# An attention and convolution kernel on Trainium2: quarter 1 of an upsampling begun earlier, edge columns on ScalarE, casts and a load of the next image moved, outer loop written out

## The chip, the cores and the metric

The kernel runs on one core of one Trainium2 chip. The metric is the device time of one execution in microseconds (us), as the median of three runs. PE is TensorE (its weight loads are PEld), DVE is VectorE, ACT is ScalarE, POOL is GpSimd, SP is SyncE, which here only issues DMAs.

## What is computed

The input `x` is (4, 256, 64, 64): four images. Layer 0 is dense attention over the 4096 pixels of each image. Layer 1 splits the channels: the low branch (first 128 channels) makes queries, keys and values by 3x3 convolutions at full size, the high branch makes them at half size (32x32), both go through channel attention with 8 heads, and the high result is upsampled by two.

```python
x = _L0_conv_ref(...)      # softmax(q^T k) over 4096 pixels, times v, plus x
# layer 1
v_h = conv2d(x2, wv2, bv2, stride=2, pad=1) * BNS
attn_h = channel_attn(q_h, k_h, v_h, temperature)
attn_l = channel_attn(q_l, k_l, v_l, temperature)
attn_h = upsample2x_align(attn_h)      # linear in y, then in x
attn = jnp.concatenate([attn_h, attn_l], axis=1)
return conv2d(attn, w_out, b_out)      # 1x1
```

## The kernel before

Every engine has one hand-written program, and these are ordered only by semaphores. Each program has an outer loop over the four images: `pe.Fori(0, B)` (L600), `act.Fori(0, B)` (L880), `dve.Fori(0, B)` (L1292), on POOL one written-out image and then `pool.Fori(1, B)` (L1576), on SP `sp.Fori(0, B - 1)` (L317). Fori is a loop that the engine itself runs with registers and a branch. Inside lie two more: over chunk pairs of the projection, and over the query groups of the attention (L621 on PE). Everything else of an image stands written out once. Every matrix product is made of three matmuls on high and low parts (`three`, L339 to L341), so each result is stored as a high part (ACT, rounded) and a low part (DVE, a subtraction, `sub`, L963).

Image b ends as follows. PE runs the last half-size value convolution (`half_conv`, 9 taps of 3 matmuls each) with two `gram` products of the high branch placed between its taps (L677 to L682). The second gram starts a chain of small DVE and ACT steps, `chain(b, 1, step)`: norms, the softmax of the attention matrix, then `fold_weights` (PE, L591) that multiplies it into the output weights, whose high and low parts `fold` are made by ACT (L841) and DVE (L963, which counts `f_lo`). The values are not multiplied by the attention matrix: they are upsampled (attention over channels and upsampling over pixels commute), and the output is computed from folded weights. `output(q, s, low)` is one bank of 512 pixels of quarter q, its low branch first and its high branch on top of it. There are 32 such calls an image.

The upsampling is done by DVE in four quarters. For a quarter, `up_across` makes the difference of neighbouring columns, copies the two edge columns (L1222) and multiplies by two tables (L1224, L1225), `up_across_add` adds (L1232, L1234). `up_down` takes the difference of rows (L1242) and one product (L1250), `up_down_add` the other product (L1256) and two sums (L1258, L1260). Each step waits for the steps before it by the counter `up_d`. Then ACT makes the high part (`up_high`, L942) and DVE the low part (`up_lo_quarter`, L963), which counts `up_l`; PE waits for `up_l` before the high calls of that quarter. Quarter 0 is done long before. Quarters 1 to 3 need the second half of the values, which ACT takes out of PSUM by `evac` (L722).

For each finished bank ACT writes the staging buffer (L954), which needs that the store of the same slot one quarter before has landed (`out_dma`). SP issues the stores (`store`, L293) and the loads of image b+1 (`load`, L278) in one order: four stores of quarter 0, a wait for `up_l` of quarter 1 (the loads overwrite its input), two loads, twelve stores, six more loads. POOL casts the first two chunks of the new image (`x_hi`, L1392) as soon as they are loaded, DVE makes their low parts (`x_split`, L963), and PE begins `project` (L379, L384) with them. ACT copies queries and keys out of PSUM (L737).

## Time and profile before

| | us |
|---|---|
| median of three runs | 2921.38 |
| lowest and highest | 2921.34, 2922.35 |
| the profiled execution | 2920.33 |
| its span in the trace | 2918.5 |
| mean granted TensorE clock | 0.99 |
| PE busy | 2846.3 (98%) |
| DVE busy | 2098.7 (72%) |
| ACT busy | 1548.7 (53%) |
| POOL busy | 539.1 (18%) |

Times in a timeline are microseconds from the start of the span. PE's matmuls overlap, and their ends are modelled, so its pace is read from the distance of their starts: 0.23 to 0.25 us for one of 512 columns. An image takes 727 us; image 0 ends at about 734, and the same stretch comes again at 1461, 2188 and 2915.

### The profile page before, as it was taken

The page shows a single profiled execution, that of the slowest core. Times are in us where ns is not written, and L with a number is a line of the kernel's source. Part 1 is how long each engine was busy: PE and PEld are TensorE (multiplying, and loading weights), DVE is VectorE, ACT ScalarE, POOL GpSimd, SP SyncE. Part 2 cuts the span into 40 slices and gives each one's busy share as a digit, 9 for nine tenths or more (in the row PEclk, how much of TensorE's full clock was granted, in tenths as well). Part 3 has the DMA queues.
Part 4 walks back from the last instruction along what each step waited for, and adds up shares of the span by engine and source line. Part 5 has one row for each costly group of instructions (what it writes and reads, how often), then busy time and mean ns, then how long its engine had stood idle before and what let it go on. Part 6 is the DMA issues. An engine that isn't in the chain of part 4 may idle for free.

```text
span 2918.5 us, 58871 instructions
## 1 busy us (share of the span) xinstructions
PE 2846.3 (98%) x20372; PEld 2653.5 (91%) x20372; DVE 2098.7 (72%) x3594; ACT 1548.7 (53%) x2771; POOL 539.1 (18%) x738
## 2 busy tenths in 40 slices
PE   7999999999899999999989999999998999999999
PEld 6999999997799999999779999999977999999997
DVE  7777777687777777767777777766777777776676
ACT  5555555534555555553455555555345555555534
POOL 3353002260200000235020000113502000011350
PEclk9999999999999999999999999999999999999999
DMA  2200000101200000010120000001011000000101
GB/s 85 76 8 8 0 0 0 56 1 48 70 1 0 0 0 0 0 56 2 51 66 1 0 0 0 0 0 56 2 62 56 1 0 0 0 0 0 56 1 59
DMA packets 22783, 60.05 MB, mean 21 GB/s; under 512 B 1890, under 2 KB 4196, under 8 KB 21348
## 3 DMA queue, kind: packets, MB, share of 16 engines
q1 hardware_dynamic: 22628, 58.14, 5.7%
q8 instruction: 78, 1.28, 0.2%
q14 instruction: 77, 0.63, 0.1%
HBM read 37.36 MB, written 20.77 MB: 20 GB/s over the span
## 4 chain that ended last, share of the span: by engine, by line
PE 88%; DVE 5%; issue 4%; ACT 1%; DMA 1%; DVEq 0%; SPq 0%; ACTq 0%; POOL 0%; POOLq 0%
PE ps L427 17%; PE ps L429 17%; PE ps L428 16%; PE ps L351 8%; PE ps L358 7%; PE ps L339 7%; PE ps L341 6%; PE ps L340 6%; DVE mx L993 1%; PE ps L469 1%; PE ps L345 1%; PE ps L364 1%; DVE vlo L963 1%; PE ps L413 1%; DMA out<-stage 0%
## 5 line engine op out<-in xcount | busy, mean ns | idle before, releaser
L427 PE MATMUL ps<-vhi,ring 128*128 128x258 f32 x4096 | 1161.1, 283 | 2.0 <-DVE stage L1061 1.1
L963 DVE TENSOR_TENSOR ring<-ps,ring 128x512 fp32r<-128x512 f32 x1084 | 739.7, 682 | 585.1 <-ACT ps L817 567.3
L429 PE MATMUL ps<-vhi,ring 128*128 128x258 f32 x4096 | 1157.4, 283 | 0.0
L428 PE MATMUL ps<-vlo,ring 128*128 128x256 f32 x4096 | 1153.2, 282 | 0.0
L816 ACT ACTIVATE ring<-ps 128x512 fp32r<-128x512 f32 x1024 | 612.8, 598 | 846.7 <-PE ps L351 846.7
L428 PEld LDWEIGHTS ps<-vlo,ring 128*128 128x128 f32 x4096 | 776.2, 189 | 44.7
L427 PEld LDWEIGHTS ps<-vhi,ring 128*128 128x128 f32 x4096 | 777.0, 190 | 37.7 <-DVE stage L1061 7.8
L429 PEld LDWEIGHTS ps<-vhi,ring 128*128 128x128 f32 x4096 | 776.6, 190 | 0.0
L817 ACT ACTIVATE ps<-ps 128x512 f32<-128x512 f32 x1024 | 607.2, 593 | 0.0
L987 DVE TENSOR_REDUCE mx<-ps 128x1 f32<-128x512 f32 x896 | 591.0, 680 | 0.8 <-PE ps L358 0.6
L351 PE MATMUL ps<-qk 128*128 (+1 forms) x1024 | 414.0, 405 | 8.6 <-DVE ring L963 6.2
L358 PE MATMUL ps<-qk,qmax 96*128 96x512 f32 x896 | 318.7, 396 | 0.0
L1398 POOL CAST qmax<-qk 96x512 fp32r (+1 forms) x28 | 17.2, 613 | 1382.5 <-PE ps L413 1357.2
L351 PEld LDWEIGHTS ps<-qk 128*128 128x128 f32 x1024 | 195.4, 191 | 22.9 <-DVE ring L963 9.1
L339 PE MATMUL ps<-whi,qk 128*128 128x256 f32 x576 | 168.9, 293 | 0.0
L341 PE MATMUL ps<-whi,qk 128*128 128x256 f32 x576 | 161.8, 281 | 0.0
L340 PE MATMUL ps<-wlo,qk 128*128 128x256 f32 x576 | 161.6, 281 | 0.0
L358 PEld LDWEIGHTS ps<-qk,qmax 96*128 96x128 f32 x896 | 154.2, 189 | 0.0
L339 PE MATMUL ps<-vhi 128*128 128x512 f32 (+1 forms) x240 | 99.8, 416 | 13.3 <-DVE vlo L963 13.3
L339 PEld LDWEIGHTS ps<-whi,qk 128*128 128x128 f32 x576 | 108.5, 188 | 4.5
L340 PEld LDWEIGHTS ps<-wlo,qk 128*128 128x128 f32 x576 | 108.6, 189 | 0.2
L341 PEld LDWEIGHTS ps<-whi,qk 128*128 128x128 f32 x576 | 108.3, 188 | 0.0
(232 smaller groups left out, 3918.8 us busy)
## 6 DMA issues: line engine op xcount, KB each, us to landing
image<-x SPq DMA_DIRECT2D x32, 512.0 KB, 4.6
out<-stage SPq DMA_DIRECT2D x64, 256.0 KB, 2.4
vhi<-d_store SPq DMA_DIRECT2D x4, 1952.0 KB, 8.4
vlo<-d_store SPq DMA_DIRECT2D x4, 1952.0 KB, 12.7
stage<-weights SPq DMA_DIRECT2D x4, 488.0 KB, 4.0
d_store<-whi SPq DMA_DIRECT2D x1, 1952.0 KB, 6.1
d_store<-wlo SPq DMA_DIRECT2D x1, 1952.0 KB, 12.4
stage<-weights SPq DMA_DIRECT2D x6, 288.0 KB, 3.0
```

The source lines that it names most:

```text
L339: pe.matmul(o, w_hi_ap, x_hi_ap, start=start, stop=False)
L340: pe.matmul(o, w_hi_ap, x_lo_ap, start=False, stop=False)
L341: return pe.matmul(o, w_lo_ap, x_hi_ap, start=False, stop=stop)
L351: pe.matmul(ps[:, 4 + t % 2, :], k_st[:, t * P:(t + 1) * P], q_st[:, bass.ds(group * CHUNK, CHUNK)], start=True, stop=True).then_inc(s_rea ...
L358: pe.matmul(ps[:, 6 + i % 2, :], qmax[0:96, qt * P:(qt + 1) * P], k_st[0:96, jc * CHUNK:(jc + 1) * CHUNK], start=True, stop=True).then_inc ...
L427: pe.matmul(ps[:, qt, 0:VC], hi, vhi_t[:, t, :], start=(t == 0), stop=False)
L428: pe.matmul(ps[:, qt, 0:C], hi, vlo_t[:, t, :], start=False, stop=False)
L429: last = pe.matmul(ps[:, qt, 0:VC], lo, vhi_t[:, t, :], start=False, stop=(t == NT - 1))
L816: act.activation(prob[:, t % 4, 0, :], ps[:, 4 + t % 2, :], ACT.Exp)
L817: act.activation(ps[:, 4 + t % 2, :], ps[:, 4 + t % 2, :], ACT.Exp).then_inc(p_full, 1)
L963: return dve.tensor_tensor(o, a, f(b_), ALU.subtract)
L987: dve.tensor_reduce(mx_t[:, i // NCH, i % NCH:i % NCH + 1], ps[:, 6 + i % 2, :], AX.X, ALU.max).then_inc(m_free, 1)
```

## The change

1. The loops over images of all five engines are Python loops now: the program holds the code of each image once more, with constants in place of the registers of that loop. The inner loops stay.
2. On PE, one tap of the last value convolution is moved from before the second gram to behind it, and `output(1, 2, True)` from before `fold_weights(b, 1)` to behind it.
3. The edge columns of `wide` are written by ACT, once for each half of the rows (`edges`), instead of by DVE once for each quarter. `UP_STEPS` goes from 12 to 11, and `up_down` of quarters 0 and 1 waits for the new counter `up_edge`.
4. `up_down(b, 1)` stands before `chain(b, 1, 4)`, the low part of the folded weights.
5. POOL's casts of the next image also wait until all upsampling steps of the image before are done.
6. SP issues the second of the two first loads after the four stores of quarter 1.

```diff
@@ -202,7 +202,7 @@
         sp_ps, sp_f, sp_hi, sp_lo, sp_z = (sem(n) for n in ("sp_ps", "sp_f", "sp_hi", "sp_lo", "sp_z"))
-        up_d, up_h, up_l = sem("up_d"), sem("up_h"), sem("up_l")
+        up_d, up_edge, up_h, up_l = sem("up_d"), sem("up_edge"), sem("up_h"), sem("up_l")
         a_dve, a_act = sem("a_dve"), sem("a_act")
@@ -210,7 +210,7 @@
-        UP_STEPS = 12
+        UP_STEPS = 11
         A_STEPS = 9
@@ -314,13 +314,14 @@
             sp.wait_ge(d_kept, 32)
-            with sp.Fori(0, B - 1) as b:
+            for b in range(B - 1):
                 load_d(b)
...
                 apart(sp)
-                load(b + 1, 0)
+                load(b + 1, 0, (0,))
                 store(b, 1)
+                load(b + 1, 0, (1,))
                 store(b, 2)
@@ -597,7 +598,7 @@
             apart(pe)
-            with pe.Fori(0, B) as b:
+            for b in range(B):
@@ -676,10 +677,10 @@
                 gram(H2[0], L2[0], True, False)
-                half_conv(ps[:, V_BANKS[1], :], value_w, 1, range(6, 8))
+                half_conv(ps[:, V_BANKS[1], :], value_w, 1, range(6, 7))
                 pe.wait_ge(t_l, b * 20 + 20)
                 gram(H2[1], L2[1], False, True).then_inc(g_ps, 1)
-                half_conv(ps[:, V_BANKS[1], :], value_w, 1, range(8, 9)).then_inc(cv_ps, 1)
+                half_conv(ps[:, V_BANKS[1], :], value_w, 1, range(7, 9)).then_inc(cv_ps, 1)
@@ -695,9 +696,10 @@
                 output(0, 3, True)
-                for s in range(3):
+                for s in range(2):
                     output(1, s, True)
                 fold_weights(b, 1)
+                output(1, 2, True)
                 pe.wait_ge(f_lo, b * 2 + 3)
@@ -720,6 +722,11 @@
                 act.activation(dst, ps[:, bank, :], ACT.Identity, bias=b_ap, scale=BNS).then_inc(cv_out, 1)
+
+            def edges(b, h):
+
+                act.wait_ge(cv_out, b * 4 + (1, 4)[h])
+                act.activation(wide[:, h * 16:(h + 1) * 16, 0:W:W - 1], v_hw[:, h * 16:(h + 1) * 16, 0:WH:WH - 1], ACT.Copy).then_inc(up_edge, 1)
@@ -877,7 +884,7 @@
             act.wait_ge(bias_s, 1)
-            with act.Fori(0, B) as b:
+            for b in range(B):
                 for s in range(2):
@@ -919,6 +926,7 @@
                 evac(v_h[:, 0:CHUNK], V_BANKS[0], bscaled[:, 4:5], b * 4 + 1)
+                edges(b, 0)
                 for h in range(HCH):
@@ -946,6 +954,7 @@
                 chain(b, 1, 1)
+                edges(b, 1)
                 chain(b, 1, 2)
@@ -1219,7 +1228,6 @@
                 dve.tensor_tensor(dx, v[:, :, 0:K], v[:, :, 1:WH], ALU.subtract).then_inc(up_d, 1)
-                dve.tensor_copy(wide[:, r0:r1, 0:W:W - 1], v[:, :, 0:WH:WH - 1]).then_inc(up_d, 1)
                 dve.wait_ge(up_d, e0 + 1)
@@ -1228,9 +1236,9 @@
                 v, e0 = v_hw[:, r0:r1], up_first(b, q)
+                dve.wait_ge(up_d, e0 + 2)
+                dve.tensor_tensor(wide_e[:, r0:r1, 1:WH], wide_e[:, r0:r1, 1:WH], v[:, :, 1:WH], ALU.add).then_inc(up_d, 1)
                 dve.wait_ge(up_d, e0 + 3)
-                dve.tensor_tensor(wide_e[:, r0:r1, 1:WH], wide_e[:, r0:r1, 1:WH], v[:, :, 1:WH], ALU.add).then_inc(up_d, 1)
-                dve.wait_ge(up_d, e0 + 4)
                 dve.tensor_tensor(wide_o[:, r0:r1, 0:K], wide_o[:, r0:r1, 0:K], v[:, :, 0:K], ALU.add).then_inc(up_d, 1)
@@ -1238,7 +1246,9 @@
                 dy, e0 = d_y(k1 - k0), up_first(b, q)
-                dve.wait_ge(up_d, e0 + 6)
+                if q < 2:
+                    dve.wait_ge(up_edge, b * 2 + q + 1)
+                dve.wait_ge(up_d, e0 + 5)
                 dve.tensor_tensor(dy, wide[:, k0:k1, :], wide[:, k0 + 1:k1 + 1, :], ALU.subtract).then_inc(up_d, 1)
@@ -1246,7 +1256,7 @@
                     dve.sem_inc(up_d, 1)
-                dve.wait_ge(up_d, e0 + 8)
+                dve.wait_ge(up_d, e0 + 7)
                 dve.tensor_tensor(up_e[:, k0 + 1:k1 + 1, :], dy, col(even, k0, k1), ALU.mult).then_inc(up_d, 1)
@@ -1254,9 +1264,9 @@
                 dve.tensor_tensor(up_o[:, k0:k1, :], dy, col(odd, k0, k1), ALU.mult).then_inc(up_d, 1)
+                dve.wait_ge(up_d, e0 + 8)
+                dve.tensor_tensor(up_e[:, k0 + 1:k1 + 1, :], up_e[:, k0 + 1:k1 + 1, :], wide[:, k0 + 1:k1 + 1, :], ALU.add).then_inc(up_d, 1)
                 dve.wait_ge(up_d, e0 + 9)
-                dve.tensor_tensor(up_e[:, k0 + 1:k1 + 1, :], up_e[:, k0 + 1:k1 + 1, :], wide[:, k0 + 1:k1 + 1, :], ALU.add).then_inc(up_d, 1)
-                dve.wait_ge(up_d, e0 + 10)
                 dve.tensor_tensor(up_o[:, k0:k1, :], up_o[:, k0:k1, :], wide[:, k0:k1, :], ALU.add).then_inc(up_d, 1)
@@ -1289,7 +1299,7 @@
             sub(wlo[:, 0:W_L], stage[:, 0:W_L], whi[:, 0:W_L]).then_inc(w_lo, 1)
-            with dve.Fori(0, B) as b:
+            for b in range(B):
                 for s in range(2):
@@ -1373,9 +1383,11 @@
                 up_across_add(b, 1)
+                up_down(b, 1)
                 chain(b, 1, 4)
                 for q in range(1, 4):
-                    up_down(b, q)
+                    if q > 1:
+                        up_down(b, q)
                     up_down_add(b, q)
@@ -1387,6 +1399,7 @@
                 pool.wait_ge(x_in[s], b * (16 * NCH // 2) + 32)
+                pool.wait_ge(up_d, 1 + b * (4 * UP_STEPS))
                 pool.wait_ge(v_ps, (b * NCH + s) * 2 + 2)
@@ -1572,9 +1585,8 @@
-            work(0, True)
-            with pool.Fori(1, B) as b:
-                work(b, False)
+            for b in range(B):
+                work(b, b == 0)
...
 def transforms():
```

## Rows read from the trace of the kernel before

**Rows 1.** Waits of TensorE, whole span: line, releaser, total us, times, longest us.

```profile
PE ps L379 <- DVE ring L963: 14.1, 4, 9.2
```

**Rows 2.** Timeline, PE, end of image 0: start, us, instruction, [idle before].

```profile
702.36 0.41 PE L339 MATMUL ps<-vhi 128*128 128x512 f32 x1
...
707.73 0.50 PE L339 MATMUL ps<-qk,qmax 128*128 128x512 f32 x1 [0.18 <-ACT image L722]
...
710.62 0.59 PE L591 MATMUL ps<-cst,attn 128*128 128x256 f32 x2
712.23 0.51 PE L339 MATMUL ps<-vhi 128*128 128x512 f32 x1 [1.01 <-DVE vlo L963]
...
718.30 0.50 PE L339 MATMUL ps<-vhi 128*128 128x512 f32 x1 [2.31 <-DVE vlo L963]
...
736.02 0.49 PE L379 MATMUL ps<-ring,whi 128*128 128x512 f32 x1 [1.73 <-DVE ring L963]
```

**Rows 3.** Timeline, PE, first chunks of image 1.

```profile
743.80 0.39 PE L339 MATMUL ps<-whi,ring 128*128 128x256 f32 x1 [1.87 <-DVE vlo L963]
...
748.36 1.09 PE L364 MATMUL ps<-qk,qmax 96*128 96x512 f32 x2 [0.99 <-DVE mx L993]
```

**Rows 4.** Timeline, DVE, end of image 0.

```profile
701.52 0.69 DVE L963 TENSOR_TENSOR vlo<-stage,vhi 128x512 fp32r<-128x512 f32 x1
...
707.80 0.42 DVE L1221 TENSOR_TENSOR image<-image 128x248 f32<-128x248 f32 x1 [0.93 <-ACT image L722]
708.14 0.17 DVE L1222 COPY image<-image 128x16 f32<-128x16 f32 x1
...
711.67 0.42 DVE L963 TENSOR_TENSOR vlo<-ps,vhi 128x256 fp32r<-128x256 f32 x1 [1.62 <-ACT vhi L841]
712.01 0.68 DVE L1242 TENSOR_TENSOR image<-image 128x512 f32<-128x512 f32 x1
...
717.03 1.22 DVE L963 TENSOR_TENSOR vlo<-image,vhi 128x1024 fp32r<-128x1024 f32 x1
...
726.83 1.45 DVE L1258 TENSOR_TENSOR image<-image 128x448 f32<-128x448 f32 x1
```

**Rows 5.** Timeline, ACT, end of image 0.

```profile
705.60 1.28 ACT L946 ACT_TABLE_LOAD   x1
...
728.86 1.06 ACT L942 ACTIVATE vhi<-image 128x1024 fp32r<-128x1024 f32 x1 [1.10 <-DVE image L1260]
...
736.05 1.28 ACT L954 ACTIVATE stage<-ps,cst 128x512 f32<-128x512 f32 x2 [2.31 <-DMA out<-stage]
739.39 2.07 ACT L737 ACTIVATE qk<-ps,cst 64x512 fp32r<-64x512 f32 x3 [2.07 <-issue]
...
743.01 1.06 ACT L732 ACTIVATE ring<-image 128x1024 fp32r<-128x1024 f32 x1 [0.43 <-DMA image<-x]
```

**Rows 6.** Timeline, POOL: the first of the two casts.

```profile
725.29 1.14 POOL L1392 CAST ring<-image 128x1024 fp32r<-128x1024 f32 x1 [90.32 <-DMA image<-x]
```

**Rows 7.** Timeline, DVE, last image: the same instruction with POOL idle.

```profile
2906.97 0.62 DVE L1258 TENSOR_TENSOR image<-image 128x448 f32<-128x448 f32 x1
```

**Rows 8.** Windows: us, PE, PEld, DVE, ACT, POOL busy, granted clock, DMA share, GB/s.

```profile
720.00:721.00 1.00, 1.00 (x4) 0.81 (x3) 1.00 (x3) 0.07 (x1) 0.00 (x0) 0.50 0.86 178
```

**Rows 9.** Chain of work at the end of image 0: start, us, what.

```profile
736.76 2.53 issue
```

**Rows 10.** Branches of PE, outer loop (L600): ns minimum, median, maximum.

```profile
L600 PEldq COMPARE_BRANCH  x2: 4231/4302/4373, 731.4 to 1458.4; - x2
```

**Rows 11.** The same of the loop inside it over query groups (L621).

```profile
L621 PEldq COMPARE_BRANCH  x28: 76/208/218, 131.1 to 2685.7; - x28
```

**Rows 12.** Stores issued from 730.65 to 732.01, image 0: issue to landing.

```profile
DMA to landing us min/median/max: 2.3/4.5/4.7
```

**Rows 13.** The 16 stores of the last image.

```profile
DMA to landing us min/median/max: 2.0/2.1/2.8
```

**Rows 14.** Timeline, SP: the loads of chunks 2 to 7 begin.

```profile
738.07 11.79 SPq L278 DMA_DIRECT2D image<-x  x6
```

## The prediction

> **What bounds the kernel now.** I read the table of the profile first: PE is busy for 98% of the span, so only 72 us in all are idle, and no change to another engine can give more unless it also mends PE's clock. The waits of PE tell which part of that lies where the change works: 14.1 us ahead of the first projection, of which 9.2 is the kernel's start, so 4.9 at the three passages from one image to the next [rows 1]. Then the timeline of PE at the end of image 0, where the reader sees five stalls in a row: 0.18, 1.01 and 2.31 us among the output calls, 1.73 ahead of the projection, then 1.87 and 0.99 in it [rows 2, 3]. The other images repeat the first three nearly to the hundredth. The stall of 2.31 is followed by half clock (granted 0.50, 1.2 GHz) from about 719.3 to 722.6 [rows 8]; eight matmuls run at 0.43 in place of 0.235 us there, 1.6 us in all.
>
> Behind the stalls stands DVE. From 707.80 it works almost without a gap, and its only hole, 1.62 us ahead of the low part of the folded weights, is a wait for ACT [rows 4]. At the passage itself the chain of work runs through ACT: after its last staging copy it shows 2.53 us without an instruction behind the loop's branch [rows 9].
>
> **The change part by part.** Times are those of image 0.
>
> Gram: a tap is three matmuls at 0.25, so the second gram starts at 702.36, not 0.75 later [rows 2]. The low keys that it waits for are written at 702.21 [rows 4]. The small DVE chain, ACT's root and its table load of 1.28 (705.60) all move by 0.75, and the table load is what holds back `evac` [rows 5]. DVE's first step of quarter 1 moves from 707.80 to 707.05 [rows 4]. PE no longer waits for `evac`: 0.18 less [rows 2].
>
> Edge columns: the copy takes 0.17, but the next step starts 0.12 after it [rows 4], so 0.12 a quarter leaves DVE. ACT has two copies more, of some 0.2 us (nearest: its other small ones, and no less than nothing); the second lies between the chain's exponential and the high part of the folded weights, for which ACT waits in any case, and ACT is 53% busy, so zero; without that cover, 0.4 an image. The wait for `up_edge` ends at about 707.7, before DVE gets there.
>
> Fold: three outputs instead of four stand ahead of it, so it starts near 709.5, not 710.62 [rows 2]. DVE in the meantime does the two steps of `up_down(b, 1)`, 1.33 us, which before stood behind the low part, in the hole of 1.62 [rows 4]. It is through at 710.5, when ACT's high part comes: the low part moves from 711.67 to 710.53, 1.14 earlier, and PE's high outputs start at 711.1 in place of 712.23. Behind it DVE has 1.33 less to do: 2.47 earlier. With one copy less, the low part of quarter 1 starts at 714.44 instead of 717.03 [rows 4], and PE goes on at 715.7 instead of 718.30 [rows 2]. Its stall there is 1.0, not 2.31.
>
> Casts: in quarter 3, a DVE step runs 1.45 us beside a cast of 1.14, and 0.62 in the last image, where there is no cast [rows 4, 6, 7]; the step before it is as long. Holding the casts back gives DVE 2 x 0.83 = 1.67. The end of DVE's quarter 3 is then 2.47 + 2 x 0.12 + 1.67 = 4.4 earlier, and ACT's high part of it starts at 724.5 instead of 728.86 [rows 5]. What comes of the casts: the first runs from 724.7 to 725.9, in the gap while ACT works, and puts the low part off by 0.3; the second also waits for the load that is moved back. DVE's two `x_split` follow at 727 to 730.5. PE needs the first at 730.0 and the second at 734.4. So the casts are hidden, with 0.7 us to spare.
>
> Outputs: from 715.7 PE has 20 calls of 0.70 and waits 0.2 for quarter 2, so it ends at 730.0. Before it ended at 734.1, so 4.1 less. In this I take full clock. PE stands idle for 0.6 and 1.0, against 1.01 and 2.31 before; stalls of 1.73 and 1.87 at the passage left the clock at 1.0. From below, the half clock stays: 1.6 us back.
>
> Loop: PE's branch of L600 lasts 4.3 us, that of an inner loop 0.21 [rows 10, 11]. It begins at 731.4 and ends at 735.8, and only then the projection starts (736.02). ACT has 2.53 behind its branch [rows 9], so L737 starts at 739.39 although PE, which began at 736.02, has its six matmuls for it done by 737.7 [rows 5]. Written out, the way into the next image is like any other step of the program: 1.9 less on PE, which starts the projection at 730.05, 5.95 earlier. The page Advanced Engine Details and Errata of the Trainium skill (Control Flow Timing) gives some 108 ns for a compare-and-branch. The inner loop's 208 ns are near that, the outer one's 4302 are not; by the page alone this part would be worth 0.1 us a passage.
>
> Stores: ACT's third staging copy of quarter 3 waited 2.31 us for a store (736.05) [rows 5]. The stores in front of it took 4.5 us to land, the same ones in the last image 2.1 [rows 12, 13]. Between these, only the loops' branches lie (and the instructions fetched for them), no load is under way. So without the branches I take 2.1: the copies then follow PE and end at 730.9. From above, they keep 4.5 (rival 1).
>
> Loads: the second of the first pair now stands behind four stores. It goes out near 722.3; its data are needed at 734.4; even at the 4.5 us of the late stores [rows 12] it lands at 726.8, and with a cast of 1.1 and an `x_split` of 1.2 behind it, it is in time. The loads of later chunks stand behind the last store: 738.07 becomes 731.6 [rows 14], and ACT's L732 that waited 0.43 for them moves from 743.01 to 736.4 [rows 5], 6.6.
>
> Passage, together: PE starts 5.95 earlier, and ACT, no longer late, shortens the stalls of 1.87 and 0.99 [rows 3], bounded by the load's 6.6. I take 6.2, close to PE's own 5.95. Constants in place of registers: no row shows them on the path, so 0, with 0 to 1 us for the whole kernel.
>
> **Sum.** 3 x 6.2 = 18.6 at the passages, and 4.0 at the end of the last image (outputs alone, no branch, no casts): 22.6. The profiled execution took 2920.3 (span 2918.5), so 2897.7; the median stood 1.05 above it, so 2899.
>
> **Rivals.**
>
> 1. The stores go on landing late. They set ACT's last copies, these the last store, and that the loads: a passage gives the 4.4 by which the stores are issued earlier. For it: what delays them is inferred from two rows only, and quarter 1's stores now share the queue with a load. Against: the last image. 3 x 4.4 + 4.0 = 17.2, 2904.
>
> 2. The half clock remains in the outputs, 1.6 us in four images: 22.6 - 6.4 = 16.2, 2905. It could also come at the passage instead. For: it came in all four images. Against: the stall before it is less than half.
>
> 3. Both casts get in ahead of the low part of quarter 3: it waits until 727.0, `up_l` comes at 728.2 and PE waits 1.0. 22.6 - 3.0, 2902.
>
> 4. Writing out the loop doesn't do what it says: the way into a new copy costs the fetch that the branch cost. Then PE loses its 1.9 and the stores stay late: 3 x 4.1 + 4.0 = 16.3, 2905.
>
> 5. Slower. The inner loops' branches are cheap now because their target is at hand (0.21 us, 28 times) [rows 11]. In a copy that lies otherwise in memory, an inner body could fall apart so that its branch costs what the outer one does. There are 8 such returns an image on each engine, 32 in all. It decides from 22.6 / 32 = 0.7 us each; at the 2.53 of ACT [rows 9] it is 81 us lost against 22.6 won: 2979. For it: nothing in the rows but the price of the outer branch. Against: the inner bodies are the same code as before, and all 28 returns of PE's were cheap.
>
> **How the numbers follow.** Forecast 0.55 (2895 to 2902), rival 1 0.17, rival 2 0.12, rival 3 0.05, rival 4 0.06, rival 5 0.05. Predicted time 2899. The low end: each passage 7.0 (the load of the later chunks lands 0.4 sooner than the 4.8 read here, and nothing else holds), the last image 4.1, 1 for the constants: 26, 2894. The high end holds rivals 1 and 2 together: 3 x (4.4 - 1.0) + 2.5 = 12.7, 2909. About 0.2% (5.8 us) is what a measurement of this kernel can tell from no change. Every case but rival 5 lies beyond that: faster 0.94, the same 0.02, slower 0.04.
>
> **What would show it.** In the trace of the changed kernel: the low part of the folded weights 1.1 earlier against the last tap, with no hole of 1.62 before it on DVE; a stall of about 1.0 ahead of quarter 1's high outputs and granted clock 1.0 behind it; DVE's quarter 3 steps at 0.62 beside no cast; the first projection within 0.3 us of the last output; no branch of an outer loop; stores of quarter 2 landing in 2.1 us; image periods of 720.8 in place of 727. If the periods are near 722.6, the stores or the clock kept their share; if they lie above 727, an inner loop's branch has become dear.

## The result and the profile after

The changed kernel took 2894.63 us in the median of four runs (2892.29 to 2896.53), beside 2921.86 of the kernel before on the same chip: a ratio of 0.9907, 95% interval 0.9895 to 0.9920, 27.2 us less. Forecast were 2899 and a range of 2894 to 2909. The profiled execution is the slowest of the four, 2896.53 with a span of 2894.8, so against the profiled execution of before it is 23.8 less, where the sum said 22.6.

TensorE's waits over the whole span: line, releaser, total us, times, longest us. L340, L365, L380 are the L339, L364, L379 of before.

```profile
PE ps L340 <- DVE vlo L972: 13.0, 31, 1.1
PE ps L365 <- DVE mx L1002: 11.2, 12, 3.2
PE ps L380 <- DVE ring L972: 9.1, 1, 9.1
```

The wait ahead of the first projection of an image is gone, but for the kernel's start [rows 1]. The waits for low parts were 28.1 in total and are 13.0. But the middle line has grown from 6.7 to 11.2, with one of 3.2: that is what came in their place.

The timeline of PE at the end of image 0, to be laid beside [rows 2, 3]:

```profile
711.04 0.50 PE L340 MATMUL ps<-vhi 128*128 128x512 f32 x1 [0.34 <-DVE vlo L972]
...
715.86 0.50 PE L340 MATMUL ps<-vhi 128*128 128x512 f32 x1 [1.06 <-DVE vlo L972]
...
730.35 0.40 PE L380 MATMUL ps<-ring,whi 128*128 128x512 f32 x1
...
736.33 0.39 PE L340 MATMUL ps<-whi,ring 128*128 128x256 f32 x1 [0.18 <-DVE vlo L972]
...
743.16 1.39 PE L365 MATMUL ps<-qk,qmax 96*128 96x512 f32 x2 [3.24 <-DVE mx L1002]
```

Of the five stalls 0.18, 1.01, 2.31, 1.73 and 1.87 two are left among the outputs, 0.34 and 1.06, and one of 0.18. The first projection starts at 730.35 and not at 736.02. Then PE stands 3.24 ahead of a score, where it stood 0.99. This is the first of three passages, and the other two aren't like it; the same score there:

```profile
1463.82 1.10 PE L365 MATMUL ps<-qk,qmax 96*128 96x512 f32 x2 [1.23 <-DVE mx L1002]
...
2182.04 1.10 PE L365 MATMUL ps<-qk,qmax 96*128 96x512 f32 x2 [1.43 <-DVE mx L1002]
```

DVE, for [rows 4]:

```profile
706.88 0.42 DVE L1230 TENSOR_TENSOR image<-image 128x248 f32<-128x248 f32 x1 [0.84 <-ACT image L724]
...
709.23 0.69 DVE L1252 TENSOR_TENSOR image<-image 128x512 f32<-128x512 f32 x1
...
710.57 0.42 DVE L972 TENSOR_TENSOR vlo<-ps,vhi 128x256 fp32r<-128x256 f32 x1
...
714.58 1.22 DVE L972 TENSOR_TENSOR vlo<-image,vhi 128x1024 fp32r<-128x1024 f32 x1
...
723.55 0.62 DVE L1268 TENSOR_TENSOR image<-image 128x448 f32<-128x448 f32 x1
...
725.84 1.23 DVE L972 TENSOR_TENSOR vlo<-image,vhi 128x1024 fp32r<-128x1024 f32 x1 [1.13 <-ACT vhi L950]
726.98 1.22 DVE L972 TENSOR_TENSOR ring<-image,ring 128x1024 fp32r<-128x1024 f32 x1
729.14 1.23 DVE L972 TENSOR_TENSOR ring<-image,ring 128x1024 fp32r<-128x1024 f32 x1 [0.94 <-POOL ring L1405]
```

The hole of 1.62 is filled by the two steps of `up_down(b, 1)`, and the low part of the folded weights (710.57) follows with no idle time. In quarter 3 the step that took 1.45 takes 0.62.

ScalarE and GpSimd, for [rows 5, 6]:

```profile
724.74 1.06 ACT L950 ACTIVATE vhi<-image 128x1024 fp32r<-128x1024 f32 x1 [1.19 <-DVE image L1270]
...
728.45 2.79 ACT L963 ACTIVATE stage<-ps,cst 128x512 f32<-128x512 f32 x4 [0.92 <-PE ps L342]
731.93 2.07 ACT L744 ACTIVATE qk<-ps,cst 64x512 fp32r<-64x512 f32 x3 [0.69 <-PE ps L385]
...
737.81 1.06 ACT L739 ACTIVATE ring<-image 128x1024 fp32r<-128x1024 f32 x1 [2.41 <-DMA image<-x]
```

```profile
724.87 1.04 POOL L1405 CAST ring<-image 128x1024 fp32r<-128x1024 f32 x1 [89.96 <-DVE image L1270]
727.69 1.41 POOL L1405 CAST ring<-image 128x1024 fp32r<-128x1024 f32 x1 [1.78 <-DMA image<-x]
```

No staging copy waits for a store any more (it was 2.31), and nothing stands before L744 but a wait for PE (it was 2.07 of issue). The line to look at is the last of ACT's: its copy of the next 512 columns waits 2.41 for a load, where it waited 0.43. From this copy hangs PE's 3.24. The load is one of the two issued behind the last store; first their issue on SP's queue (start, us), then the time from issue to landing of these two loads, of the three last stores of quarter 2 and of the four of quarter 3:

```profile
732.65 9.28 SPq L278 DMA_DIRECT2D image<-x  x5
```

```profile
DMA to landing us min/median/max: 5.1/5.5/5.9
...
DMA to landing us min/median/max: 2.5/2.5/2.5
...
DMA to landing us min/median/max: 3.0/4.0/4.3
```

In the second and third passage the same copy waits only 0.38 and 0.59. There the four stores of quarter 3 took 2.1 in the median, and the load behind them 4.1 and 4.3. What stands beside the slow stores of the first passage is a row of the DMA queues (packets, MB, share), window 729 to 733, which the windows 1451.5 to 1455.5 and 2169.5 to 2173.5 don't have:

```profile
q8 instruction: 1, 0.02, 2.5%
```

One of these four stores also held SP's queue for 1.56 us, where the others took 0.33 to 0.43. The copy's wait in the second passage:

```profile
1458.46 1.06 ACT L739 ACTIVATE ring<-image 128x1024 fp32r<-128x1024 f32 x1 [0.38 <-DMA image<-x]
```

Windows of the changed kernel, the granted clock being the third number from the right (0.50 is 1.2 GHz):

```profile
719.00:722.00 3.00, 2.87 (x13) 2.02 (x12) 2.96 (x7) 2.77 (x4) 0.00 (x0) 1.00 0.54 203
743.50:746.50 3.00, 3.00 (x8) 2.17 (x8) 2.66 (x5) 0.00 (x0) 2.15 (x1) 0.50 0.78 248
1464.00:1467.00 3.00, 2.88 (x13) 1.93 (x13) 2.87 (x6) 0.90 (x2) 2.39 (x1) 1.00 0.66 199
2184.00:2187.00 3.00, 3.00 (x12) 2.61 (x11) 1.98 (x3) 1.85 (x3) 0.98 (x1) 0.50 0.63 193
```

The half clock of [rows 8] has left the outputs, and has come back behind the stall in the passage, in two of three images here.

The first scores (L364, now L365) of images 1, 2 and 3 start at 745.3, 1472.2 and 2199.4 before and at 737.9, 1460.5 and 2178.6 after, while that of image 0 starts at 18.1 and 18.0. So 20.8 of the 23.7 by which the span shrank lie in the three passages and what leads to them (forecast 18.6), and 2.9 behind the last (forecast 4.0).

From one image's first high output to the next image's, the three periods were 727.1, 726.8 and 727.2 and are 722.7, 718.0 and 720.2. Forecast was 720.8 for each. The mean is 720.3, but only the third is near it: the first has the stall of 3.24 and half clock behind it, the second has neither.

### The profile page after: what moved, and what is told of

Same layout as the page of the kernel before. It is cut to its first block, busy times and chain, and to the rows that moved or that the text cites. A ratio compares the mean times of both kernels' runs of the same rounds, so it can differ in the third digit from the quotient of the medians.

```text
span 2894.8 us, 56335 instructions
## 1 busy us (share of the span) xinstructions
PE 2841.5 (98%) x20372; PEld 2651.9 (92%) x20372; DVE 2093.7 (72%) x3578; ACT 1551.3 (54%) x2779; POOL 538.9 (19%) x738
## 3 DMA queue, kind: packets, MB, share of 16 engines
q8 instruction: 70, 1.15, 0.2%
## 4 chain that ended last, share of the span: by engine, by line
PE 90%; DVE 6%; issue 2%; ACT 2%; DMA 0%; DVEq 0%; ACTq 0%; SPq 0%; POOL 0%; POOLq 0%
PE ps L428 17%; PE ps L430 17%; PE ps L429 17%; PE ps L352 8%; PE ps L359 7%; PE ps L340 7%; PE ps L342 6%; PE ps L341 6%; DVE mx L1002 1%; PE ps L470 1%; ACT qk L744 1%; PE ps L346 1%; DVE vlo L972 1%; PE ps L414 1%; PE ps L365 1%
## 5 line engine op out<-in xcount | busy, mean ns | idle before, releaser
L340 PE MATMUL ps<-whi,qk 128*128 128x256 f32 x576 | 169.0, 293 | 0.0
L340 PEld LDWEIGHTS ps<-whi,qk 128*128 128x128 f32 x576 | 108.5, 188 | 4.5
L340 PE MATMUL ps<-vhi 128*128 128x512 f32 (+1 forms) x240 | 97.7, 407 | 6.1 <-DVE vlo L972 5.6
```

The source lines that it names most:

```text
L340: pe.matmul(o, w_hi_ap, x_hi_ap, start=start, stop=False)
```

## The experiments

Each kernel was timed in up to five rounds, in turn with the kernel before on the same chip. That one's medians were 2921.39 (the first four), 2920.56 (the next four), 2920.02 (the next three) and 2920.78 (the last). The first two ask whether loops or order carry the gain, the next two undo one small edit each.

**Loops alone.** The kernel before, with the five loops over images written out.

```diff
-            with pe.Fori(0, B) as b:
+            for b in range(B):
```

> The kernel before with only the loops over images written out. Theory: without the branches PE loses its restart of 1.9 us, ACT its 2.5 us, and the stores of quarter 2 land in about 2.5 us instead of 4.5, so ACT's last copies and the loads behind them come 2 to 3 us earlier. The outputs keep their stalls of 1.01 and 2.31 us and the half clock behind. 3 x 2.3 = 7 us less than before: 2915. Rival (stores are late for another reason): the loads stay at 738.1 and the passage gains only the 0.4 us of ACT's wait for them, 1 to 2 us in all: 2920.

2911.15: 10.2 less, ratio 0.9955 to 0.9979, and more than expected. PE's timeline:

```profile
717.65 0.50 PE L339 MATMUL ps<-vhi 128*128 128x512 f32 x1 [2.39 <-DVE vlo L963]
...
730.59 0.50 PE L339 MATMUL ps<-vhi 128*128 128x512 f32 x1 [1.08 <-DVE vlo L963]
...
746.45 1.39 PE L364 MATMUL ps<-qk,qmax 96*128 96x512 f32 x2 [3.40 <-DVE mx L993]
```

No stall ahead of the projection, and the same new one of 3.40 in the passage as in the changed kernel (1.33 and 1.75 in the other two). The stall belongs to the written out loops, not to the new order.

Not all of the 10.2 lies where the branches were. From the first high output of an image to the third score of the next, this trace is 1.2, 2.7 and 2.7 shorter than that of before (35.0, 32.9, 33.3 against 36.1, 35.5, 36.0), 6.5 of the 9.4 by which the span shrank. Some 50 us into images 1, 2 and 3 every trace has another stretch at half clock, 10.2 us long in all three before and 6.8 here. Other kernels with written out loops have 10.2 there too, so that part may be chance. What constants in place of registers give was not measured apart from the branches.

**All but the loops.** The changed kernel with its five loops kept.

```diff
-            for b in range(B):
+            with pe.Fori(0, B) as b:
```

> The changed kernel with the loops over images as before, all else changed. Theory: the outputs end 4.1 us earlier in each image as in the changed kernel, the stall ahead of quarter 1 is 1.06 and the clock stays full there, but PE stands 1.8 us at its branch and ACT 2.5, and the stores take 4.5 us to land. 3 x 4.2 + 4.2 = 17 us less than before: 2905. Rival (the loop carries most of the gain): less than 10 us gained, 2912 or more.

2904.02: 17.4 less than the kernel before. The restart is back, at ACT as issue, and so are the waits for stores:

```profile
731.24 1.27 ACT L963 ACTIVATE stage<-ps,cst 128x512 f32<-128x512 f32 x2 [1.28 <-DMA out<-stage]
734.73 2.07 ACT L744 ACTIVATE qk<-ps,cst 64x512 fp32r<-64x512 f32 x3 [2.23 <-issue]
```

The last three stores of quarter 2, from issue to landing: first the kernel with the loops alone written out (issued 729.9 to 731.0), then this one (726.4 to 727.6).

```profile
DMA to landing us min/median/max: 2.0/2.2/2.2
```

```profile
DMA to landing us min/median/max: 2.8/4.0/4.2
```

So the late stores of quarter 2 [rows 12] come with the loops. The profile's list of DMA queues counts 78 and 77 instruction packets (1.28 and 0.63 MB) in the kernel before and in this one, and 70 and 43 (1.15 and 0.35 MB) in the changed kernel and in the one of the loops alone. The windows tell where they lie: 731 to 733 of the kernel before and 726 to 728.5 of this one each have a packet of queue q14 beside late stores (4.6 and 4.0 in the median), 729 to 732 of the loops alone has none beside stores of 2.2, and where its stores of quarter 3 took 4.2 (732 to 735.6) there is one of q8. How one packet slows a store isn't shown, and not each does: the last image of before has three, and its stores take 2.8 at most.

**Casts free.** The changed kernel without the one added wait of GpSimd.

```diff
-                pool.wait_ge(up_d, 1 + b * (4 * UP_STEPS))
```

> The changed kernel without the wait of POOL's casts for the upsampling. Theory: the first cast now starts when its load lands, near 720.4, and one DVE step of quarter 2 or 3 takes 1.2 to 1.5 us instead of 0.6; the second starts as before at the landing of the moved load, near 727.7. DVE's quarter 3 ends 0.8 later, PE waits about 0.5 for its low part: 0 to 0.5 us a passage slower, 2895 to 2896.5 against 2894.6. Rival (the casts do harm where they stand now, beside the last low part and x_split): equal or up to 1 us a passage faster, down to 2892.

2895.60 (2895.05 to 2901.38): nothing that can be told from the changed kernel's own spread. Yet the cast does what it was taken to do: it starts at 719.88 beside DVE's quarter 2, and PE stands longer.

```profile
722.40 0.50 PE L340 MATMUL ps<-vhi 128*128 128x512 f32 x1 [0.98 <-DVE vlo L972]
...
737.28 0.39 PE L340 MATMUL ps<-whi,ring 128*128 128x256 f32 x1 [0.18 <-DVE vlo L972]
743.15 1.10 PE L365 MATMUL ps<-qk,qmax 96*128 96x512 f32 x2 [2.29 <-DVE mx L1002]
```

L340 starts at 737.28, not 736.33, and yet the score that hangs on the load starts at 743.15, not 743.16. Counted from the first high output (710.74 here, 711.04 there) L340 is 1.25 later and the score 0.29: in this passage the load's landing swallowed most of the delay. In the second it didn't, where the copy waits little for the load: from high output to score are 31.5 here and 30.1 in the changed kernel, and 30.7 against 30.3 in the third. That is 2.1 in all, too little to stand out of runs that differ by 4, and this execution has fewer stretches of half clock than the profiled one of the changed kernel.

**Both first loads together.** The changed kernel with the second load ahead of the stores of quarter 1 again.

```diff
-                load(b + 1, 0, (0,))
+                load(b + 1, 0)
                 store(b, 1)
-                load(b + 1, 0, (1,))
```

> The changed kernel with both first loads ahead of the stores of quarter 1, as before. Theory: the first store of quarter 1 stands behind two loads and lands 6 to 7 us after its issue, near 724.3; ACT's first copy of quarter 2 waits for it some 1.4 us and starts near 724.3, which puts the high part of quarter 3 off by 0.2 to 0.4 us: no more than 0.4 us a passage, 2894.6 to 2896. Rival (the moved load is what keeps ACT's copies on time): 1.4 us a passage, 2899.

2897.16 (2893.36 to 2899.09), and 2894.63 and 2896.23 with it moved: nothing that can be told. A staging copy waits 1.54 for a store that now takes 5.4 us, but this too is made up ahead of the load that binds (L738 at 736.61, with 2.37 of wait). From high output to score the three passages are 0.1 shorter, 0.2 and 0.5 longer than in the changed kernel.

**One load more moved: a test of what binds now.** The pair of the second 1024 columns goes out ahead of the stores of quarter 3, as soon as that quarter's low part is written.

```diff
                 store(b, 2)
+                sp.wait_ge(up_l, b * 4 + 4)
+                apart(sp)
+                load(b + 1, 1)
                 store(b, 3)
-                for c2 in range(1, NCH // 2):
+                for c2 in range(2, NCH // 2):
```

> The changed kernel, with one more load moved: the next image's second pair of 512 columns is issued ahead of the stores of quarter 3, behind a wait for that quarter's low part (trace of the changed kernel: 727.6), instead of behind the last store (732.65). There it landed only after 5.1, ScalarE's copy of it waited 2.4 (at 737.81), and TensorE stood 3.24 at 743.16. My theory, that this landing now bounds the passage from image to image: the load is issued at about 727.8 and lands by 733, the wait at 737.8 goes, TensorE's stall shrinks to about 1, so 1 to 2.4 in each of three passages: 2888 to 2892, against 2894.6. Rival A, that the two loads only hold back the stores of quarter 3 (4.0 to 4.3 now) and the copies that wait for the next use of the staging buffer: the same time as the changed kernel, 2894 to 2896. Rival B, that the load's packets stretch the stores of quarter 2 and with them the last copies of the outputs: slower by 1 to 2 a passage, 2898 to 2901.

2888.62 (2888.14 to 2889.57), 7.6 less than the changed kernel on the same chip. This version beats both kernels: 0.9891 of the kernel before (0.9876 to 0.9906). PE, then ACT, then the window behind the former stall, then the landing of the early loads and of the stores of quarter 3:

```profile
714.44 0.50 PE L343 MATMUL ps<-vhi 128*128 128x512 f32 x1 [1.05 <-DVE vlo L975]
734.91 0.39 PE L343 MATMUL ps<-whi,ring 128*128 128x256 f32 x1 [0.18 <-DVE vlo L975]
739.36 1.09 PE L368 MATMUL ps<-qk,qmax 96*128 96x512 f32 x2 [0.86 <-DVE mx L1005]
```

```profile
734.01 1.06 ACT L742 ACTIVATE ring<-image 128x1024 fp32r<-128x1024 f32 x1
```

```profile
739.50:742.50 3.00, 2.90 (x12) 1.95 (x13) 2.86 (x5) 1.25 (x2) 2.03 (x1) 1.00 0.91 295
```

```profile
DMA to landing us min/median/max: 5.8/6.2/6.6
...
DMA to landing us min/median/max: 6.7/6.9/6.9
```

The early load took longer itself (6.2, not 5.5) and stretched the stores from 4.0 to 6.9, as rival A feared; but no engine waits for these stores in the passage. In the second passage a staging copy waits 1.02 for a store of quarter 2, and PE doesn't feel it. ACT's copy no longer waits for the load, the stall is 0.86 and not 3.24 (0.87 and 0.86 in the other passages, for 1.23 and 1.43), and full clock stays in all three. The runs lie within 1.5 us; those of the changed kernel span 4.2.

**Order undone.** The changed kernel with DVE's and PE's order of before.

```diff
-                for s in range(2):
+                for s in range(3):
                     output(1, s, True)
                 fold_weights(b, 1)
-                output(1, 2, True)
...
-                up_down(b, 1)
                 chain(b, 1, 4)
                 for q in range(1, 4):
-                    if q > 1:
-                        up_down(b, q)
+                    up_down(b, q)
```

> The changed kernel with its order on VectorE and TensorE undone: quarter 1's vertical difference behind the folded low part again, the weights folded behind three low outputs of quarter 1, and two taps again ahead of the last gram. Edges on ScalarE, casts, loads and written out loops stay. My theory: the folded low part is no later, but quarter 1's low part comes 2 to 2.7 later (dy and its product stood 709.2 to 710.6 in a hole and would now stand behind it), so that TensorE's stall ahead of high quarter 1 grows from 1.06 to about 2.3 and all outputs end 1.2 to 2 later in each of four images: 2900 to 2902. Rival: the later steps are bound by VectorE's quarters 2 and 3 with slack (0.13 of stall there) and the passage by the landing of the next loads, so the time is lost only in part: 2896 to 2898.

2907.01, 10.8 more than the changed kernel on the same chip and worse than expected. The stalls of image 0 are the 0.93 and 2.38 foreseen. The windows behind the larger one, in images 0 and 1 (2 is like 1), show the rest:

```profile
719.50:722.50 3.00, 3.00 (x14) 2.42 (x13) 2.93 (x8) 1.83 (x3) 0.00 (x0) 1.00 0.69 249
1443.50:1446.50 3.00, 3.00 (x9) 2.32 (x8) 2.93 (x8) 1.59 (x3) 0.00 (x0) 0.50 0.86 273
```

14 matmuls in 3 us at full clock, 9 at half: five matmuls of 0.235 lost, 1.2 us. The stall ahead is the same 2.38 us in images 0 and 1, so its length alone doesn't decide whether the clock falls. In this trace each passage has such a stretch too, the changed kernel's has two.

**Edges on DVE again.** Order, casts, loads and loops as in the changed kernel.

```diff
+                dve.tensor_copy(wide[:, r0:r1, 0:W:W - 1], v[:, :, 0:WH:WH - 1]).then_inc(up_edge, 1)
...
-                edges(b, 0)
...
-                edges(b, 1)
```

> The changed kernel with the edge columns copied by VectorE again, one small copy in each quarter; order, casts, loads and written out loops stay. My theory: each copy costs VectorE 0.12 to 0.2; that of quarter 0 and of quarter 1 lie ahead of the folded low part or beside waits for ScalarE's evacuation, those of quarters 2 and 3 lie ahead of low parts on which TensorE no longer waits, so 0.2 to 0.6 an image: 2895 to 2897, within 0.1% of the changed kernel. Rival: every copy lies on the path, also through its wait on its engine, and 4 x 0.2 in each of 4 images are 3.2: 2898. That ScalarE's copies of the edges are themselves late (VectorE waits for them) would give less than the changed kernel: 2893 to 2894.

2896.29 (2893.95 to 2897.44), and 2896.23 with the edges on ScalarE: nothing. PE's stalls ahead of the high outputs are the same 0.34 and 1.06.

**The changed kernel once more**, with no edit.

> The changed kernel itself once more, on the same chip as the three others, so that they stand against it and not only against the kernel before. Expected: 2892 to 2897, as before, with the spread of single runs made by the stretches at half clock behind TensorE's stall in the passages (742 to 747 of the trace) and not by any other work. If its runs agree within 1 here, the spread seen before belongs to that chip or hour.

2896.23 (2892.74 to 2896.56), 24.3 below the kernel before of that chip. So the gain is 24 to 27, and the spread of some 4 us comes again. The nine runs fall into two groups, three from 2892.3 to 2892.8 and six from 2895.9 to 2896.6. The profiled one of each set is from a different group: spans of 2891.0 here and 2894.8 there. They do the same work; here the clock stood at half for 34 us before the last output, there for 48. Of the stretches that make the difference only one lies in a passage (2184), the others at 23 and some 50 us into images. So where the clock falls differs between executions of one program, and a single trace shows one of them.

**Order alone**, on the kernel before:

```diff
-                for s in range(3):
+                for s in range(2):
                     output(1, s, True)
                 fold_weights(b, 1)
+                output(1, 2, True)
...
+                up_down(b, 1)
                 chain(b, 1, 4)
                 for q in range(1, 4):
-                    up_down(b, q)
+                    if q > 1:
+                        up_down(b, q)
```

> The kernel before with the change of order alone: quarter 1's vertical difference ahead of the folded low part, weights folded behind two low outputs of quarter 1, one tap instead of two ahead of the last gram. Edges on VectorE, casts free, both first loads ahead of the stores of quarter 1, loops kept. Undoing the order in the changed kernel cost 10.8 to 12.4 (2907.0 against 2894.6 and 2896.2): stalls of 0.93 and 2.38 instead of 0.34 and 1.06, and a stretch at half clock of 3.41 behind the larger one in three of four images. My theory, that the order's gain doesn't depend on the rest: about 11 here, 2909 to 2911. Rival: here as before, the image's end waits for the late stores of quarter 2 (4.1 to 4.7 from issue to landing) and PE restarts at half clock, so that of the 1.9 an image won ahead of the outputs only the last image's comes through whole: 2913 to 2916.

2909.43: 10.6 less (0.9947 to 0.9974), as in the theory. The stalls ahead of the high outputs are 0.44 and 0.99, a copy still waits 2.17 for a store and ACT 2.05 behind its branch; the gain comes through regardless. Part of it is clock: the four stretches of half clock in the outputs, 1.6 us each by the prediction's count, are gone.

**The three small edits alone**, on the kernel before:

```diff
-                load(b + 1, 0)
+                load(b + 1, 0, (0,))
                 store(b, 1)
+                load(b + 1, 0, (1,))
...
+                edges(b, 0)
...
-                dve.tensor_copy(wide[:, r0:r1, 0:W:W - 1], v[:, :, 0:WH:WH - 1]).then_inc(up_d, 1)
...
+                pool.wait_ge(up_d, 1 + b * (4 * UP_STEPS))
```

> The kernel before with the three small edits alone: edge columns by ScalarE, casts held back, the next image's second load behind the stores of quarter 1. Order and loops as before. The changed kernel lies 26.6 below the kernel before; written out loops alone gave 10.2, the order undone 10.8 to 12.4, which leaves some 4 to 6. Undone one by one in the changed kernel, casts, loads and edges each gave 1 or less, as there the landing of the next loads covers them. My theory, that here nothing covers the casts (3.0 each in the trace of before, and VectorE's quarter 3 stretched beside them): 3 to 5 gained, 2916 to 2918. Rival, that the late stores of quarter 2 cover it as well: 2919 to 2921.

2912.74 (2910.37 to 2915.27): 7.3 less (0.9964 to 0.9983), more than thought. The first projection of image 1 starts after 0.24 of idle time instead of 1.73, and of GpSimd's casts neither meets quarter 3 (the second starts at 731.24):

```profile
728.13 1.05 POOL L1402 CAST ring<-image 128x1024 fp32r<-128x1024 f32 x1 [92.46 <-DVE image L1269]
```

**Early load with free casts.** The kernel that beat both, without the casts' wait.

```diff
-                pool.wait_ge(up_d, 1 + b * (4 * UP_STEPS))
```

> The kernel of the early load (2888.6) without the casts' wait. In the changed kernel that wait brought nothing that could be told (2895.6 without, 2894.6 and 2896.2 with): TensorE stood 0.98 instead of 0.13 ahead of quarter 2, but the landing of the next loads set the end of the passage. With the early load that cover is gone. My theory: about 1 later in each of three passages and in nothing else, 2891 to 2892.5. Rival, that another wait still covers it (VectorE's 3.7 and 1.6 for ScalarE's projected values at 732.6 and 737.1): 2888 to 2889.

2892.53 (2891.37 to 2892.96), 3.9 more than with the wait, though the two kernels weren't timed side by side (the kernel before stood at 2920.56 and 2920.02 beside them). PE stands 0.98 ahead of quarter 2 (721.18), as in the changed kernel with free casts. PE, and the DVE step of quarter 2 that meets the cast (in the changed kernel a step of these 217 elements took 0.38):

```profile
740.11 1.10 PE L368 MATMUL ps<-qk,qmax 96*128 96x512 f32 x2 [0.87 <-DVE mx L1005]
```

```profile
718.77 1.22 DVE L1245 TENSOR_TENSOR image<-image 128x217 f32<-128x217 f32 x1
```

From high output to score the three passages are 0.9, 0.9 and 0.5 longer than in the kernel with the wait, 2.2 of the 3.2 between the two spans; this trace also has 3.4 us more of half clock. With the load out of the way the wait's effect stands clear of the runs' spread.

**The small edits without the casts' wait**, on the kernel before, to see which of the three carries the 7.3:

```diff
-                pool.wait_ge(up_d, 1 + b * (4 * UP_STEPS))
```

> The kernel before with the edge columns by ScalarE and the second load behind the stores of quarter 1, but with free casts: the last kernel of the three small edits (7.3 below the kernel before) less its wait. With the early load the casts' wait was worth 3.9 in three passages. My theory, that of the three small edits the casts' wait carries most and the other two little: 4 to 6 dearer than with it, so 1 to 3 below the kernel before, 2917 to 2919. Rival, that moving the second load carries it, as the casts then can't both fall into VectorE's quarter 3 whatever their wait: 2912.5 to 2914.5.

2920.16 (2916.07 to 2922.55, ratio 0.9986 to 1.0004): 0.6 less than the kernel before, where 1 to 3 were expected. A DVE step of quarter 3 is long again:

```profile
724.74 1.46 DVE L1251 TENSOR_TENSOR image<-image 128x448 f32<-128x448 f32 x1
```

The two differ by 7.4, so the casts' wait accounts for the 7.3; of edges and the second load nothing can be told here either. The traces' passages from high output to score differ by 1.4, 2.0 and 1.0, which is 4.4 of it.

The three kernels with one part each add up: 10.2 + 10.6 + 7.3 = 28.1, beside 24 to 27 for the whole. Order and small edits together gave 17.4 where their sum is 17.9. The 1 to 4 that is missing in the whole fits the cover that the load gave the casts in the first passage and the half clock behind its stall, but each of these differences carries 2 or more of spread, so it isn't shown.

## Why the prediction was right, and where not

The sign, the range and most steps held; 22.6 was forecast against 23.8 in the profiled execution, and 24 to 27 between medians. The range was met with luck: its low end is written as 2894, but its own terms (3 x 7.0 + 4.1 + 1 = 26.1, from a median of 2921.4) give 2895.3, and 2894.63 lies below that.

**Order: right to a tenth.** Low folded part 710.57 (forecast 710.53), high outputs 711.04 (711.1), low part of quarter 1 714.58 (714.44), PE 715.86 with 1.06 of stall (715.7 with 1.0). The chance taken on the clock came out: 1.00 in the outputs, so rival 2 fell in its first form. The order alone is worth 10.6. That this is 2.65 an image, near the 2.47 and 0.12 of DVE's working, says nothing: with the clock the working has 4.1 an image at the end of the outputs, and in the trace of the order alone part of it goes again, as the casts still stand in quarter 3 (PE waits 0.96 ahead of its high outputs) and a copy waits 2.17 for a store.

**Loops: the mechanism right, and in the passages the size.** No branch of an outer loop is left, PE and ACT cross without a gap, and the inner branches stayed cheap, which ends rival 5, and rival 4 with it (L622 is the former L621):

```profile
L622 PEldq COMPARE_BRANCH  x28: 76/208/223, 131.2 to 2665.6; - x28
```

In the sum the loops had what a passage gives beyond the outputs, 6.2 - 4.1, some 6 in all. They gave 10.2 alone and 7.8 to 9.4 in the changed kernel (2904.02 against 2896.23 and 2894.63), but 6.5 of the 10.2 in the passages of the trace; for the rest the prediction had 0 to 1, and the runs don't say whether it is more than the clock's chance. That the price sits in where the branch goes, and not in the compare, fits what the Trainium skill says on its page Runtime: NRT & Kernel Launch (Instruction fetch mechanics): a taken branch whose target isn't in the current window of instructions forces a DMA fetch before execution goes on. The trace agrees as far as it reaches: 4302 ns for the outer one [rows 10], 208 for the inner, and fewer instruction packets without the outer loops.

**Stores: right but for the first passage.** "Between these, only the loops' branches lie ... So without the branches I take 2.1" holds for quarter 2 where the loops alone are written out (2.2) and roughly in the changed kernel (2.5, one 4.6), and no copy waited for a store. In the second and third passage of the changed kernel it holds for quarter 3 too (2.1). But in the first the stores of quarter 3 took 4.0 beside an instruction packet, and SP was through with them at 732.65, not 731.6. The sum had no such packet once the branches were gone.

**Loads: a term mis-sized in the first passage.** "The loads of later chunks ... 738.07 becomes 731.6, and ACT's L732 ... moves from 743.01 to 736.4." It started at 737.81, 1.4 later: 1.05 from the issue, and the rest from a landing of 5.1 instead of 4.8. PE was 5.7 us earlier at the projection but only 5.2 at the score behind it. The prediction said that the load bounds the passage, and took 6.2 for all three; it didn't ask what a longer stall there does to the clock. That is the place where rival 2's other sentence, "it could also come at the passage instead", came true: half clock at 743.5 and at 2184. In the other two passages the copy waited 0.38 and 0.59, and the load was no later than forecast. The early load takes all three stalls to 0.87 or less and this half clock away, and gains 7.6 us. By the two traces of the changed kernel 2.9 to 3.3 of that is time from high output to score; half clock in all was 48 and 34 us there and 31 with the early load.

**Casts: right locally, misplaced in the sum.** Both steps of quarter 3 went to 0.62, and the casts in their new place held nobody but the second `x_split` (0.94, not on the path; PE had no gap before 736.33), so rival 3 fell. Their share of 1.67 an image, 5.0 in all, came as 7.3 in the kernel before, 3.9 with the early load, and in the changed kernel as nothing that the medians tell, with some 2 in the passages of the traces. A DVE step of 217 elements took 1.22 beside a cast and 0.38 alone. The Trainium skill (SBUF — State Buffer, Who interferes with whom) has a DVE instruction with two SBUF inputs contend with a GpSimd instruction that reads SBUF, and this trace agrees with it.

**Edges.** 0.12 an image reached PE in the sum, through the low part of quarter 1, 0.5 in all; 0.1 was found, and the runs can't tell either from nothing. In quarters 2 and 3 DVE's tenths are not on the path: the timeline shows no stall ahead of their high outputs.

**Why the total came out near.** The three periods became 4.4, 8.7 and 7.0 shorter, 6.7 in the mean, where 6.2 was written for each. The first fell short by the load and the half clock, the others gave more than the sum had, and how long the clock stood at half moved the total by up to 4 from run to run. The mechanism was right, and that the total is within 1.2 of the profiled execution is in part luck.

## What to carry to other kernels

When a change takes stalls away in front of a transfer, reckon the new time from the issue and the landing of that transfer and not from the engine's own gain; if it binds, moving its issue ahead of stores that nobody waits for is the next edit, even if it makes those stores slower. An edit that measures as nothing may be covered in part, or be smaller than the runs' spread: compare each repeat of the same stretch in the traces, and undo it again once the cover is gone, as the casts' wait shows with less than the spread, 3.9 and 7.3 us in three surroundings. One repeat doesn't stand for the others: the stall of 3.24 was 1.23 and 1.43 in the next two passages. The end of an outer loop whose body was a whole image's program showed as a branch of 4.3 us on PE and as 2.0 to 2.5 us without an instruction on ACT at each turn, that of an inner one as 0.2: read both from the trace before writing a loop out.

## What was not expected of the hardware

Stores of 256 KB that landed in 2.0 to 2.2 us took 2.8 to 4.2 where loops of all engines end beside them, and 4.0 to 4.3 in one passage of a kernel without these loops, in each case with one or more packets of an instruction queue beside them; with two loads of 512 KB in front they took 6.7 to 6.9, in windows in which the DMA engines' mean busy share was 0.87 or more. And TensorE's clock fell to half behind a stall of 2.38 in images 1 and 2 and stayed full behind the same stall in image 0 of the same execution. Two executions of the changed kernel differ by 3.8 us and by 14 us of half clock, most of it not at the end of an image. With the early load the spread was 1.5 in four runs; that its shorter stalls made it so isn't shown.
